# The last block's end: own product and x put into the accumulators, one instruction a tile behind the weights' products

## The chip, the cores and the metric

The kernel runs on one core of a Trainium2 chip. The metric is the time of the kernel on the device in microseconds (us). Times of single instructions come from one profiled execution.

## What is computed

One layer of a graph network over 4096 nodes of 256 features, after a layer norm with relu, added to its input:

```python
h = jnp.maximum(_layernorm(x, axis=-1), 0.0)          # x: 4096 x 256
deg = jnp.sum(adj, axis=1, keepdims=True) + 1e-05     # adj: 4096 x 4096
out = (adj / deg) @ h @ W_neigh.T + b_neigh + h @ W_self.T + b_self
x = x + jax.nn.relu(out)
```

All is float32.

## The kernel before

The rows of the result are made in Q = 8 blocks of 512 rows (4 tiles of 128). For each block the adjacency matrix comes in U = 16 units of 256 columns, 512 KB each, so S = 128 units in all. The engines run through the units in one fixed order, written out by hand: lists such as `own_at` and `weigh_at` say after which unit each piece of other work is done. Semaphores carry what one engine waits for from another, and each engine works through its own queue in order.

Float32 operands are split into a high and a low part, and a product is three matmuls (high x high, low x high, high x low). For each unit ScalarE writes the high part (L307), VectorE the low part (L424) and, for most units, adds the unit to a running total of the degrees (L440), and TensorE multiplies (L652, and L668 to L670 at the end of a block) into two banks of PSUM, one for each half k of the features. Blocks alternate between banks 0, 1 and banks 2, 3 (`MAIN`). The last block, number 7, uses banks 2 and 3.

For each block there is also:

- the own product h @ W_self (`own_product`, L702): 24 matmuls of 256 columns into banks 4 and 5 (`SMALL`), two tiles a bank. VectorE adds the biases and writes it to the buffer `own` (`take_own`, L528), which the profile calls `shared`.
- the degrees: VectorE folds the total (L449), transposes it (L472) and sums runs (L478). TensorE joins the partitions by a small product with `fold` (`sum_degrees`, L714), and four short VectorE instructions (`degrees`, L512 to L519) make the degree in `deg[:, 0]` and its reciprocal in `deg[:, 1]`.
- the product with W_neigh: ScalarE writes the high part `p_hi` of the two accumulators (`product_high`, L353), VectorE the low part `p_lo` (`product_low`, L505), and TensorE does 24 matmuls of 256 columns (`weigh`, L724; for the last block `weigh_last`, L738 and L743, into banks 4, 5, 0, 1, one tile a bank, called `TAIL`).
- the end: result of the weights' product times the reciprocal degree, plus `own`; relu; plus x; store.

In the last block TensorE closes half k=0 over units 126 and 127 (`close_last(0)`, L684 to L686, 12 matmuls), then does the degree matmul, then half k=1, then `weigh_last`. There each half is done with all high products of the four tiles first (L738) and the four low products behind them (L743). Behind it VectorE joins the four tiles (L613), and for tile 0 ScalarE does the relu (L384) and GpSimd the addition of x (L299), while VectorE does both in one instruction for tiles 1, 2 and 3 (L618). SyncE issues the stores of tiles 0, 1 and 3 (L222), ScalarE that of tile 2 (L387).

Of the kernel before, what the change touches and what calls it, by code (L numbers as in the profile page):

```python
# [5 lines left out]
P = 128  # L6
ALU = mybir.AluOpType
# [11 lines left out]
UI = 4  # L19
# [3 lines left out]
def gnn_layer(nc, x, adj, wn, ws, bn, bs, out):  # L23
# [51 lines left out]
    with ExitStack() as ctx:  # L75
# [3 lines left out]
        def sem(name):  # L79
            return ctx.enter_context(nc.semaphore(name))  # L80
# [83 lines left out]
        s_joined = sem("rows_joined")  # L164
        s_relu = sem("relu_ready")
        s_final = sem("rows_final")
        s_last = sem("last_rows_joined")
        s_tail = [sem(f"last_rows_final{b}") for b in range(UI)]
        s_out = sem("out_stored")

# [2 lines left out]
        SUMMED = 7  # L173

        TAIL = [4, 5, 0, 1]

        block = ctx.enter_context(nc.Block())

        @block.sync
        def _(sp):  # L180
            def load_x(p):
                sp.dma_start(x_sb[:, 2 * p:2 * p + 2, :], x[:, 2 * p:2 * p + 2, :]).then_inc(s_x[p], 16)

            def load_unit(s):
                q, u = order[s]
                if s >= RAW:
                    old = s - RAW
                    if old == 0:
                        sp.wait_ge(s_used, 1)
                    else:  # L190
                        sp.wait_ge(s_hi, old)
                        sp.wait_ge(s_lo, old)
                    if by_vector[old]:
                        sp.wait_ge(s_add, vector_added[old])
                sp.dma_start(adj_raw[:, s % RAW, :, :], adj[q, u, :, :, :]).then_inc(s_raw[s % RAW], 16)

            def store_rows(q):
                rows = slice(q * UI, (q + 1) * UI)
                sp.wait_ge(s_final, 16 * q + 16)
                sp.dma_start(out[:, rows, :], x_sb[:, rows, :]).then_inc(s_out, 16)  # L200

            sp.dma_start(x_sb[:, 0, :], x[:, 0, :]).then_inc(s_x[0], 16)
            for s in range(S):
                load_unit(s)
                if s in (2, 3, 4):
                    load_x(s)
                if s >= 7 and s % 2 == 1 and (s + 3) // 2 < PAIRS:
                    load_x((s + 3) // 2)
                if s == 9:
                    sp.dma_start(w_raw[:, :, 0, :], wn).then_inc(s_w, 16)  # L210
                if s == 11:
                    sp.dma_start(w_raw[:, :, 1, :], ws).then_inc(s_w, 16)
                if s == 13:
                    sp.dma_start(b_raw[:, 0, :], bn.broadcast_to([P, F])).then_inc(s_b, 16)
                    sp.dma_start(b_raw[:, 1, :], bs.broadcast_to([P, F])).then_inc(s_b, 16)
                for q in range(Q - 1):
                    if s == min(weigh_at[q] + 13, S - 1):
                        store_rows(q)
            for b in (0, 1, 3):
                row = slice((Q - 1) * UI + b, (Q - 1) * UI + b + 1)  # L220
                sp.wait_ge(s_tail[b], 1)
                sp.dma_start(out[:, row, :], x_sb[:, row, :]).then_inc(s_out, 16)  # L222
            sp.wait_ge(s_out, 16 * (Q - 1 + UI))

        @block.gpsimd
        def _(pool):
# [57 lines left out]
            for s in range(S):  # L284
# [9 lines left out]
                for q in range(Q):  # L294
                    if s == weigh_at[q] + 9 and q < Q - 1:
                        add_x(q)
            row = (Q - 1) * UI
            pool.wait_ge(s_relu, Q)
            nc.gpsimd.tensor_tensor(x_sb[:, row, :], x_sb[:, row, :], own[:, 0, :], ALU.add).then_inc(s_tail[0], 1)  # L299

        @block.scalar
        def _(act):
# [61 lines left out]
            for s in range(1, S):  # L364
                split_unit(s)
                for p in range(1, PAIRS):
                    if s == make_at[p]:
                        make_h(p)
                    if s == split_at[p]:
                        split_h(p)  # L370
                if s == 28:
                    act.wait_ge(s_w, 32)
                    nc.scalar.activation(w_hi[:, :, :, :], w_raw[:, :, :, :], ACT.Copy).then_inc(s_whi, 1)
                for q in range(Q):
                    for n in range(16):
                        if s == move_at[q] + n // 2:
                            move_squares(q, n)
                    if s == product_at[q]:
                        product_high(q)
                    if s == weigh_at[q] + 8:  # L380
                        relu(q)
            product_high(Q - 1)
            act.wait_ge(s_last, 1)
            nc.scalar.activation(own[:, 0, :], own[:, 0, :], ACT.Relu).then_inc(s_relu, 1)  # L384
            act.wait_ge(s_tail[2], 1)
            row = slice((Q - 1) * UI + 2, (Q - 1) * UI + 3)
            nc.scalar.dma_start(out[:, row, :], x_sb[:, row, :]).then_inc(s_out, 16)  # L387

        @block.vector
        def _(dve):  # L390
# [130 lines left out]
            def take_own(q):  # L521
                if q == 0:
                    dve.wait_ge(s_bsum, 1)
                else:
                    dve.wait_ge(s_final, 16 * q)
                for n in range(2):
                    dve.wait_ge(s_own, 2 * q + n + 1)
                    taken = nc.vector.tensor_tensor(own[:, 2 * n:2 * n + 2, :],  # L528
                                                    banks[:, SMALL[n], :].rearrange("p (t f) -> p t f", t=2),
                                                    b_sum[:, :, :].broadcast_to([P, 2, F]), ALU.add)  # L530
                taken.then_inc(s_owned, 1)

# [71 lines left out]
            fold_sums(Q - 1)  # L604
            flip_sums(Q - 1)
            sum_runs(Q - 1)
            degrees(Q - 1)
            product_low(Q - 1)
            dve.wait_ge(s_owned, Q)
            dve.wait_ge(s_rdeg, Q)  # L610
            for t in range(UI):
                dve.wait_ge(s_weighed, 2 * (Q - 1) + t + 1)
                nc.vector.scalar_tensor_tensor(out=own[:, t, :], in0=banks[:, TAIL[t], 0:F], scalar=deg[:, 1, t:t + 1],  # L613
                                               in1=own[:, t, :], op0=ALU.mult, op1=ALU.add).then_inc(s_last, 1)
            for t in range(1, UI):
                row = (Q - 1) * UI + t
                dve.wait_ge(s_last, t + 1)
                nc.vector.scalar_tensor_tensor(out=x_sb[:, row, :], in0=own[:, t, :], scalar=0.0, in1=x_sb[:, row, :],  # L618
                                               op0=ALU.max, op1=ALU.add).then_inc(s_tail[t], 1)

        @block.tensor
        def _(pe):
# [69 lines left out]
            def own_product(q):  # L692

                pe.wait_ge(s_ht, 16 * q + 16)
                if q == 0:
                    pe.wait_ge(s_wlo, 1)
                else:
                    pe.wait_ge(s_joined, q)
                for t in range(UI):
                    for k in range(KC):  # L700
                        for n, (part, w) in enumerate(((0, w_hi), (0, w_lo), (1, w_hi))):
                            last = nc.tensor.matmul(banks[:, SMALL[t // 2], (t % 2) * F:(t % 2 + 1) * F], ht[:, part, t, k, :],  # L702
                                                    w[:, k, 1, :], start=(k == 0 and n == 0), stop=(k == KC - 1 and n == 2))
                    if t % 2 == 1:
                        last.then_inc(s_own, 1)

# [21 lines left out]

            def weigh_last():

                pe.wait_ge(s_owned, Q)
                pe.wait_ge(s_plo, 2 * (Q - 1) + 1)
                for k in range(KC):
                    if k == KC - 1:
                        pe.wait_ge(s_phi, 2 * Q)
                    for t in range(UI):
                        for n, w in enumerate((w_hi, w_lo)):
                            nc.tensor.matmul(banks[:, TAIL[t], 0:F], p_hi[:, k, t * P:(t + 1) * P], w[:, k, 0, :],  # L738
                                             start=(k == 0 and n == 0), stop=False)
                    if k == KC - 1:  # L740
                        pe.wait_ge(s_plo, 2 * Q)
                    for t in range(UI):
                        last = nc.tensor.matmul(banks[:, TAIL[t], 0:F], p_lo[:, k, t * P:(t + 1) * P], w_hi[:, k, 0, :],  # L743
                                                start=False, stop=(k == KC - 1))
                        if k == KC - 1:
                            last.then_inc(s_weighed, 1)

# [4 lines left out]
            for s in range(1, S - 2):  # L752
# [4 lines left out]
                for q in range(Q):  # L757
# [3 lines left out]
                        weigh(q)  # L761
                    if q < Q - 1 and s == degrees_at[q]:
                        sum_degrees(q)
            close_last(0)
            sum_degrees(Q - 1)
            close_last(1)
            weigh_last()

# [32 lines left out]
```

## Time and profile before

| | |
|---|---|
| median of 3 runs | 412.75 us (411.62 to 413.25) |
| time of the profiled execution | 410.01 us |
| its span, first to last instruction | 408.2 us |
| TensorE busy with matmuls | 401.6 us, 98% of the span |
| VectorE busy | 357.7 us, 88% |
| ScalarE busy | 256.6 us, 63% |
| granted TensorE clock | 1.00 |

The span and all times below are of the profiled execution, counted from its first instruction. The median is of other runs, and its level isn't quite that of the profiled one. PE is TensorE's matmuls and PEld its weight loads, DVE is VectorE, ACT is ScalarE, POOL is GpSimd, SP is SyncE. A "q" behind an engine's name means its queue, which issues a transfer. The time a matmul takes in such a row includes its way through the array, so consecutive matmuls overlap, and the distance of their starts is their pace.

### The profile page before, as it was taken

The page shows a single profiled execution, that of the slowest core. Times are in us where ns is not written, and L with a number is a line of the kernel's source. Part 1 is how long each engine was busy: PE and PEld are TensorE (multiplying, and loading weights), DVE is VectorE, ACT ScalarE, POOL GpSimd, SP SyncE. Part 2 cuts the span into 40 slices and gives each one's busy share as a digit, 9 for nine tenths or more (in the row PEclk, how much of TensorE's full clock was granted, in tenths as well). Part 3 has the DMA queues.
Part 4 walks back from the last instruction along what each step waited for, and adds up shares of the span by engine and source line. Part 5 has one row for each costly group of instructions (what it writes and reads, how often), then busy time and mean ns, then how long its engine had stood idle before and what let it go on. Part 6 is the DMA issues. An engine that isn't in the chain of part 4 may idle for free.

```text
span 408.2 us, 5645 instructions
## 1 busy us (share of the span) xinstructions
PE 401.6 (98%) x1941; PEld 338.3 (83%) x1941; DVE 357.7 (88%) x478; ACT 256.6 (63%) x329; POOL 78.2 (19%) x112
## 2 busy tenths in 40 slices
PE   8999999999999999999999999999999999999995
PEld 5888888888888888888888888888888888888884
DVE  6899999999999699797899897599979889589954
ACT  5787666739932479545938866492985667397501
POOL 4567776500000020000010010001001000000000
PEclk9999999999999999999999999999999999999999
DMA  8999999987988569987778789478885898836211
GB/s 311 406 304 345 297 337 278 266 237 212 281 254 226 145 213 215 366 241 197 257 180 289 215 218 322 170 207 192 225 337 177 198 313 234 258 131 206 52 53 51
DMA packets 28652, 96.05 MB, mean 235 GB/s; under 512 B 3152, under 2 KB 4688, under 8 KB 28624
## 3 DMA queue, kind: packets, MB, share of 16 engines
q1 hardware_dynamic: 22864, 75.77, 52.4%
q0 software_dynamic: 5328, 19.40, 25.0%
q10 hardware_dynamic: 432, 0.52, 0.4%
q8 instruction: 15, 0.25, 0.3%
q14 instruction: 13, 0.11, 0.1%
HBM read 87.82 MB, written 4.19 MB: 225 GB/s over the span
## 4 chain that ended last, share of the span: by engine, by line
PE 97%; DVE 1%; DMA 1%; ACT 0%; issue 0%; DVEq 0%
PE banks L652 79%; PE banks L702 6%; PE banks L724 5%; PE banks L668 2%; PE banks L669 2%; PE banks L670 2%; PE banks L629 1%; DMA x_sb<-x_in 1%; PE banks L684 0%; PE banks L738 0%; PE banks L685 0%; PE banks L686 0%; DVE shared L613 0%; PE banks L714 0%; DVE stats L393 0%; PE banks L743 0%
## 5 line engine op out<-in xcount | busy, mean ns | idle before, releaser
L424 DVE TENSOR_TENSOR adj_lo<-adj_raw,adj_hi 128x1024 fp32r<-128x1024 f32 x127 | 154.1, 1216 | 19.7 <-ACT adj_hi L307 19.3
L307 ACT ACTIVATE adj_hi<-adj_raw 128x1024 fp32r<-128x1024 f32 x127 | 133.8, 1059 | 52.2 <-PE banks L652 43.8
L652 PE MATMUL banks<-adj_hi,h_hi 128*128 128x512 f32 x472 | 127.6, 392 | 0.0
L652 PE MATMUL banks<-adj_hi,h_lo 128*128 128x512 f32 x472 | 126.2, 389 | 0.0
L652 PE MATMUL banks<-adj_lo,h_hi 128*128 128x512 f32 x472 | 126.1, 389 | 0.0
L440 DVE TENSOR_TENSOR total<-total,adj_raw 128x1024 f32<-128x1024 f32 x90 | 109.7, 1218 | 0.0
L341 ACT ACTIVATE ht<-shared 32x512 fp32r<-32x512 f32 x128 | 80.7, 631 | 43.1 <-DVE shared L499 24.2
L652 PEld LDWEIGHTS banks<-adj_hi,h_lo 128*128 128x128 f32 x472 | 88.6, 188 | 18.7
L652 PEld LDWEIGHTS banks<-adj_lo,h_hi 128*128 128x128 f32 x472 | 88.6, 188 | 18.4
L652 PEld LDWEIGHTS banks<-adj_hi,h_hi 128*128 128x128 f32 x472 | 87.2, 188 | 17.4 <-issue 0.5
L258 POOL DMA_DIRECT2D total<-adj_in x12 | 10.3, 857 | 119.0 <-PE banks L652 119.0
L353 ACT ACTIVATE p_hi<-banks 128x512 fp32r<-128x512 f32 x16 | 9.0, 595 | 37.5 <-PE banks L724 21.3
L702 PE MATMUL banks<-w_hi,ht 128*128 128x256 f32 x128 | 24.3, 283 | 0.0
L310 ACT ACTIVATE shared<-x_sb,shift,rstd 128x256 f32<-128x256 f32 x32 | 17.5, 592 | 10.3 <-POOL shift L237 8.2
L505 DVE TENSOR_TENSOR p_lo<-banks,p_hi 128x512 fp32r<-128x512 f32 x16 | 10.4, 682 | 15.3 <-ACT p_hi L353 15.3
L246 POOL DMA_DIRECT2D shared<-adj_in x12 | 10.5, 878 | 59.9 <-PE banks L652 49.8
L702 PEld LDWEIGHTS banks<-w_hi,ht 128*128 128x128 f32 x128 | 20.5, 191 | 0.3
L702 PE MATMUL banks<-w_lo,ht 128*128 128x256 f32 x64 | 18.1, 283 | 0.0
L233 POOL TENSOR_TENSOR rstd<-rstd,consts 128x2 f32<-128x2 f32 x14 | 17.5, 1247 | 1.1
L272 POOL DMA_DIRECT2D x_sb<-shared x7 | 7.1, 1014 | 53.2 <-ACT shared L357 53.2
L724 PE MATMUL banks<-w_hi,p_lo 128*128 128x256 f32 x56 | 15.8, 283 | 0.0
L724 PE MATMUL banks<-w_lo,p_hi 128*128 128x256 f32 x56 | 15.8, 283 | 0.0
(74 smaller groups left out, 312.5 us busy)
## 6 DMA issues: line engine op xcount, KB each, us to landing
adj_raw<-adj_in SPq DMA_DIRECT2D x128, 512.0 KB, 5.4
total<-adj_in POOLq DMA_DIRECT2D x16, 512.0 KB, 6.2
shared<-adj_in POOLq DMA_DIRECT2D x14, 512.0 KB, 7.8
x_sb<-x_in SPq DMA_DIRECT2D x14, 256.0 KB, 7.0
x_sb<-shared POOLq DMA_DIRECT2D x7, 512.0 KB, 7.6
rows_out<-x_sb SPq DMA_DIRECT2D x7, 512.0 KB, 3.0
rows_out<-x_sb SPq DMA_DIRECT2D x3, 128.0 KB, 1.8
x_sb<-x_in ACTq DMA_DIRECT2D x1, 256.0 KB, 4.3
```

The costliest lines, as they stand in the source:

```text
L233: nc.gpsimd.tensor_tensor(rstd[:, cols], rstd[:, cols], consts[:, 1, :], ALU.pow).then_inc(s_rstd, 1)
L246: pool.dma_start(total_dma[:, q, :, :], adj[q, u, :, :, :], accum_op=ALU.add).then_inc(s_dadd[q], 16)
L258: pool.dma_start(total[:, q % 2, :, :], adj[q, n, :, :, :], accum_op=ALU.add).then_inc(s_pre[q % 2], 16)
L307: nc.scalar.activation(adj_hi[:, s % RING, :, :], adj_raw[:, s % RAW, :, :], ACT.Copy).then_inc(s_hi, 1)
L310: return nc.scalar.activation(slot, x_sb[:, t, :], ACT.Relu, bias=shift[:, t:t + 1], scale=rstd[:, t:t + 1])
L341: nc.scalar.activation(ht[feats, :, :, :, rows].rearrange("p l t k r -> p l (t k) r"), shared[rows, 0:low + 1:low, :].rearrange("p l (n f) ...
L424: nc.vector.tensor_tensor(adj_lo[:, r, :, :], adj_raw[:, s % RAW, :, :], adj_hi[:, r, :, :].bitcast(F32), ALU.subtract).then_inc(s_lo, 1)
L440: nc.vector.tensor_tensor(total[:, q % 2, :, :], total[:, q % 2, :, :], adj_raw[:, s % RAW, :, :], ALU.add).then_inc(s_add, 1)
L505: nc.vector.tensor_tensor(p_lo[:, k, :], banks[:, MAIN[q % 2][k], :], p_hi[:, k, :].bitcast(F32), ALU.subtract).then_inc(s_plo, 1)
L652: done = nc.tensor.matmul(banks[:, MAIN[q % 2][k], :], m[:, j, k * P:(k + 1) * P], part[:, r, a, :], start=(j == 0 and stage == 0), stop=F ...
L702: last = nc.tensor.matmul(banks[:, SMALL[t // 2], (t % 2) * F:(t % 2 + 1) * F], ht[:, part, t, k, :], w[:, k, 1, :], start=(k == 0 and n = ...
L724: last = nc.tensor.matmul(banks[:, SMALL[t // 2], (t % 2) * F:(t % 2 + 1) * F], m[:, k, cols], w[:, k, 0, :], start=(k == 0 and n == 0), s ...
```

## The change

The value of a tile's row is relu(w / deg + own) + x, where w is the product with W_neigh and own the own product with the biases. This is the same as max((w + deg * (own + x)) / deg, x). In the last block the changed kernel works by the second form:

- The own product is made in the four banks of `TAIL`, one tile each, and taken from there.
- VectorE adds x to `own` for all four tiles in one instruction, ahead of `degrees`.
- The degree matmul moves in front of `close_last(0)`.
- `own` times the degree is written into the accumulators of the four tiles: tiles 0 and 1 by ScalarE, 2 and 3 by VectorE (the seeds).
- The weights' products add to them. In each half they are ordered by tile, so that a tile's low product stands directly behind its two high ones.
- One VectorE instruction a tile multiplies by the reciprocal degree and takes the maximum with x. The relu of ScalarE and the addition of GpSimd are gone.
- SyncE stores tiles 0 and 2, ScalarE tiles 1 and 3.

```diff
+        def own_place(q, t):
+            return banks[:, TAIL[t], 0:F] if q == Q - 1 else banks[:, SMALL[t // 2], (t % 2) * F:(t % 2 + 1) * F]
...
-            for b in (0, 1, 3):
+            for b in (0, 2):
                 row = slice((Q - 1) * UI + b, (Q - 1) * UI + b + 1)
                 sp.wait_ge(s_tail[b], 1)
                 sp.dma_start(out[:, row, :], x_sb[:, row, :]).then_inc(s_out, 16)
...
-            row = (Q - 1) * UI
-            pool.wait_ge(s_relu, Q)
-            nc.gpsimd.tensor_tensor(x_sb[:, row, :], x_sb[:, row, :], own[:, 0, :], ALU.add).then_inc(s_tail[0], 1)
...
+            act.wait_ge(s_above, 1)
+            act.wait_ge(s_deg, 3 * Q)
+            act.wait_ge(s_owned, Q)
+            for t in (0, 1):
+                seeded = nc.scalar.activation(banks[:, TAIL[t], 0:F], own[:, t, :], ACT.Copy, scale=deg[:, 0, t:t + 1])
+            seeded.then_inc(s_seed[0], 1)
             product_high(Q - 1)
-            act.wait_ge(s_last, 1)
-            nc.scalar.activation(own[:, 0, :], own[:, 0, :], ACT.Relu).then_inc(s_relu, 1)
-            act.wait_ge(s_tail[2], 1)
-            row = slice((Q - 1) * UI + 2, (Q - 1) * UI + 3)
-            nc.scalar.dma_start(out[:, row, :], x_sb[:, row, :]).then_inc(s_out, 16)
+            for b in (1, 3):
+                row = slice((Q - 1) * UI + b, (Q - 1) * UI + b + 1)
+                act.wait_ge(s_tail[b], 1)
+                nc.scalar.dma_start(out[:, row, :], x_sb[:, row, :]).then_inc(s_out, 16)
...
-                    taken = nc.vector.tensor_tensor(own[:, 2 * n:2 * n + 2, :],
-                                                    banks[:, SMALL[n], :].rearrange("p (t f) -> p t f", t=2),
+                    if q == Q - 1:
+                        placed = banks[:, TAIL[2 * n]:TAIL[2 * n] + 2, 0:F]
+                    else:
+                        placed = banks[:, SMALL[n], :].rearrange("p (t f) -> p t f", t=2)
+                    taken = nc.vector.tensor_tensor(own[:, 2 * n:2 * n + 2, :], placed,
                                                     b_sum[:, :, :].broadcast_to([P, 2, F]), ALU.add)
...
             sum_runs(Q - 1)
+            dve.wait_ge(s_owned, Q)
+            nc.vector.tensor_tensor(own[:, :, :], own[:, :, :], x_sb[:, (Q - 1) * UI:, :], ALU.add).then_inc(s_above, 1)
             degrees(Q - 1)
+            dve.wait_ge(s_above, 1)
+            for t in (2, 3):
+                seeded = nc.vector.tensor_scalar(banks[:, TAIL[t], 0:F], own[:, t, :], deg[:, 0, t:t + 1], None, ALU.mult)
+            seeded.then_inc(s_seed[1], 1)
             product_low(Q - 1)
-            dve.wait_ge(s_owned, Q)
             dve.wait_ge(s_rdeg, Q)
             for t in range(UI):
+                row = (Q - 1) * UI + t
                 dve.wait_ge(s_weighed, 2 * (Q - 1) + t + 1)
-                nc.vector.scalar_tensor_tensor(out=own[:, t, :], in0=banks[:, TAIL[t], 0:F], scalar=deg[:, 1, t:t + 1],
-                                               in1=own[:, t, :], op0=ALU.mult, op1=ALU.add).then_inc(s_last, 1)
-            for t in range(1, UI):
-                row = (Q - 1) * UI + t
-                dve.wait_ge(s_last, t + 1)
-                nc.vector.scalar_tensor_tensor(out=x_sb[:, row, :], in0=own[:, t, :], scalar=0.0, in1=x_sb[:, row, :],
-                                               op0=ALU.max, op1=ALU.add).then_inc(s_tail[t], 1)
+                nc.vector.scalar_tensor_tensor(out=x_sb[:, row, :], in0=banks[:, TAIL[t], 0:F], scalar=deg[:, 1, t:t + 1],
+                                               in1=x_sb[:, row, :], op0=ALU.mult, op1=ALU.max).then_inc(s_tail[t], 1)
...
+                if q == Q - 1:
+                    pe.wait_ge(s_plo, 2 * (Q - 1))
...
             def weigh_last():
 
-                pe.wait_ge(s_owned, Q)
-                pe.wait_ge(s_plo, 2 * (Q - 1) + 1)
+                for n in range(2):
+                    pe.wait_ge(s_seed[n], 1)
                 for k in range(KC):
-                    if k == KC - 1:
-                        pe.wait_ge(s_phi, 2 * Q)
+                    pe.wait_ge(s_phi, 2 * (Q - 1) + k + 1)
                     for t in range(UI):
-                        for n, w in enumerate((w_hi, w_lo)):
-                            nc.tensor.matmul(banks[:, TAIL[t], 0:F], p_hi[:, k, t * P:(t + 1) * P], w[:, k, 0, :],
-                                             start=(k == 0 and n == 0), stop=False)
-                    if k == KC - 1:
-                        pe.wait_ge(s_plo, 2 * Q)
-                    for t in range(UI):
-                        last = nc.tensor.matmul(banks[:, TAIL[t], 0:F], p_lo[:, k, t * P:(t + 1) * P], w_hi[:, k, 0, :],
-                                                start=False, stop=(k == KC - 1))
+                        cols = slice(t * P, (t + 1) * P)
+                        for w in (w_hi, w_lo):
+                            nc.tensor.matmul(banks[:, TAIL[t], 0:F], p_hi[:, k, cols], w[:, k, 0, :], start=False, stop=False,
+                                             skip_group_check=True)
+                        if t == 0:
+                            pe.wait_ge(s_plo, 2 * (Q - 1) + k + 1)
+                        last = nc.tensor.matmul(banks[:, TAIL[t], 0:F], p_lo[:, k, cols], w_hi[:, k, 0, :], start=False,
+                                                stop=(k == KC - 1), skip_group_check=True)
...
+            sum_degrees(Q - 1)
             close_last(0)
-            sum_degrees(Q - 1)
             close_last(1)
             weigh_last()
```

## Rows read from the trace of the kernel before

**Rows 1.** The page: the span, and the chain that ended last by engine.

```profile
span 408.2 us, 5645 instructions
...
PE 97%; DVE 1%; DMA 1%; ACT 0%; issue 0%; DVEq 0%
```

**Rows 2.** Timeline of VectorE, 388 to 394: start, length, engine, line, operation, count.

```profile
388.72 1.22 DVE L440 TENSOR_TENSOR total<-total,adj_raw 128x1024 f32<-128x1024 f32 x1
389.86 1.28 DVE L528 TENSOR_TENSOR shared<-banks,b_sum 128x512 f32<-128x512 f32 x2
...
392.52 0.69 DVE L478 TENSOR_REDUCE part<-shared 128x16 f32<-128x512 f32 x1
```

**Rows 3.** Timeline of TensorE's matmuls and weight loads, 394 to 403.3.

```profile
394.34 0.19 PEld L684 LDWEIGHTS banks<-adj_hi,h_hi 128*128 128x128 f32 x1
...
397.29 0.29 PE L714 MATMUL banks<-part,fold 128*128 128x16 f32 x2
...
397.43 0.48 PE L684 MATMUL banks<-adj_hi,h_hi 128*128 128x512 f32 x1
...
400.03 0.39 PE L686 MATMUL banks<-adj_lo,h_hi 128*128 128x512 f32 x1
...
400.25 0.28 PE L738 MATMUL banks<-w_hi,p_hi 128*128 128x256 f32 x1
...
401.69 0.28 PE L738 MATMUL banks<-w_hi,p_hi 128*128 128x256 f32 x1
...
401.81 0.19 PEld L738 LDWEIGHTS banks<-w_hi,p_hi 128*128 128x128 f32 x1
...
402.64 0.64 PE L743 MATMUL banks<-w_hi,p_lo 128*128 128x256 f32 x4
```

**Rows 4.** Timeline of ScalarE and VectorE, 397 to 406; idle time before in brackets.

```profile
397.55 0.60 ACT L353 ACTIVATE p_hi<-banks 128x512 fp32r<-128x512 f32 x1 [10.00 <-PE banks L686]
397.61 0.17 DVE L512 TENSOR_TENSOR picked<-banks,in_quarter 128x16 f32<-128x16 f32 x1 [4.41 <-PE banks L714]
...
398.03 0.17 DVE L517 TENSOR_SCALAR deg<-deg 128x4 f32<-128x4 f32 x1
...
400.45 0.60 ACT L353 ACTIVATE p_hi<-banks 128x512 fp32r<-128x512 f32 x1 [2.31 <-PE banks L686]
...
401.08 0.69 DVE L505 TENSOR_TENSOR p_lo<-banks,p_hi 128x512 fp32r<-128x512 f32 x1 [2.09 <-ACT p_hi L353]
...
403.06 1.66 DVE L613 SCALAR_TENSOR_TENSOR shared<-banks,deg,shared 128x256 f32<-128x256 f32 x4 [1.29 <-PE banks L743]
403.58 0.42 ACT L384 ACTIVATE shared<-shared 128x256 f32<-128x256 f32 x1 [2.54 <-DVE shared L613]
...
404.64 1.12 DVE L618 SCALAR_TENSOR_TENSOR x_sb<-shared,x_sb 128x256 f32<-128x256 f32 x3
```

**Rows 5.** Timeline in short windows of the end, instructions and issues one by one.

```profile
404.25 0.48 DVE L613 SCALAR_TENSOR_TENSOR shared<-banks,deg,shared 128x256 f32<-128x256 f32 x1
...
404.83 0.34 SPq L222 DMA_DIRECT2D rows_out<-x_sb  x1
...
405.22 0.43 SPq L222 DMA_DIRECT2D rows_out<-x_sb  x1
...
405.34 0.41 DVE L618 SCALAR_TENSOR_TENSOR x_sb<-shared,x_sb 128x256 f32<-128x256 f32 x1
...
405.45 0.35 ACTq L387 DMA_DIRECT2D rows_out<-x_sb  x1
...
405.79 0.36 SPq L222 DMA_DIRECT2D rows_out<-x_sb  x1
```

**Rows 6.** The stores of L222 by themselves: landing of the first and the last.

```profile
DMA to landing us min/median/max: 1.7/1.7/1.7
...
DMA to landing us min/median/max: 2.0/2.0/2.0
```

**Rows 7.** Busy time by stretch: PE, PEld, DVE, ACT, POOL, clock, DMA share, GB/s.

```profile
406.80:407.20 0.40, 0.00 (x0) 0.00 (x0) 0.00 (x0) 0.00 (x0) 0.00 (x0) 1.00 1.04 343
```

More of the change, by code:

```diff
@@ L166, in gnn_layer @@
         s_final = sem("rows_final")
-        s_last = sem("last_rows_joined")
+        s_above = sem("x_added_to_last_own_rows")
+        s_seed = [sem(f"last_rows_seeded_by_{e}") for e in ("scalar", "vector")]
         s_tail = [sem(f"last_rows_final{b}") for b in range(UI)]
@@ L701, in own_product @@
                         for n, (part, w) in enumerate(((0, w_hi), (0, w_lo), (1, w_hi))):
-                            last = nc.tensor.matmul(banks[:, SMALL[t // 2], (t % 2) * F:(t % 2 + 1) * F], ht[:, part, t, k, :],
-                                                    w[:, k, 1, :], start=(k == 0 and n == 0), stop=(k == KC - 1 and n == 2))
+                            last = nc.tensor.matmul(own_place(q, t), ht[:, part, t, k, :], w[:, k, 1, :],
+                                                    start=(k == 0 and n == 0), stop=(k == KC - 1 and n == 2))
                     if t % 2 == 1:
```

## The prediction

> **What bounds the kernel now.** The page comes first: its chain of waits runs through TensorE for 97% of the span [rows 1], so nothing off TensorE counts until TensorE has its last operand. The change touches only the last block of 512 rows. So the other views are read for the final 20 us alone, engine by engine. TensorE's part [rows 3] shows work without a gap: the closing products of units 126 and 127 (L684 to L686), the degree matmul between their two halves (L714), and from 400.25 the 24 products with the weights (L738, L743). The last group of four starts at 402.64. Up to there the engine sets the time, and neither number nor width of its matmuls changes. What follows is the tail. The view of VectorE and ScalarE [rows 4] shows that VectorE begins its four joins (L613) at 403.06, which is 0.42 after the start of the matmul that completes tile 0, and the three relu-and-add (L618) at 404.64. The finer view of the end [rows 5] shows the last of these ending at 405.34 + 0.41 = 405.75, the last store issued at 405.79, and the span closing at 408.2. The tail from 403.06 on is therefore 5.1 us, of which 2.4 lie behind the last issue.
>
> **The change, part by part.**
>
> 1. The last block's own product goes to four banks instead of two, in banks 4, 5, 0 and 1. Its 24 matmuls keep their shape. The added wait is for the low half of block 6's product, made when unit 114 was processed, while the own product stands at unit 123: nine units earlier, so nothing. VectorE reads two banks in each of two instructions as before: 0.64 each [rows 2].
>
> 2. VectorE gets one more addition, own + x over 1024 elements. The nearest row of that shape is L440 with 1.22 [rows 2]. It follows the degree runs, which end at 392.52 + 0.69 = 393.21, and ends near 394.4. VectorE stands idle until 397.61 now [rows 4], so it costs nothing. Without that cover it would cost 1.2.
>
> 3. The degree matmul moves ahead of the closing products. It needs the runs of 393.21, and TensorE comes there at 394.34 [rows 3]: 1.1 to spare. Its price, 397.43 - 397.29 = 0.14, is paid there instead of in the middle. The half k=0 ends 0.14 later (ScalarE's copy at 397.7 instead of 397.55), the half k=1 when it did.
>
> 4. Degrees and seeds. The degree matmul ends near 394.7. The steps from L512 to the end of L517 take 398.20 - 397.61 = 0.6 [rows 4], so the degree stands at about 395.3. The seeds, a multiply of 256 columns into PSUM, have no row. A ScalarE instruction over 256 columns without a scale per row takes 0.42 (L384), VectorE's joins 0.48 (L613); from below nothing, from above the 512-column copies of 0.60 and 0.69 (L353, L505) [rows 4]. I take 0.48. Two on each engine are finished by 396.4, at the upper end by 396.8. ScalarE's next work is at 397.7, TensorE needs the seeds at 400.2. The cover is 0.9 us on ScalarE at the worst, so nothing on the path.
>
> 5. The weights' products are ordered by tile: high, low-weight and low-product for tile 0, then tile 1. In the rows, 12 products take 401.69 - 400.25 = 1.44, and the 8 before the last group 402.64 - 401.69 = 0.95, 0.119 each [rows 3]. Half k=1 still begins at 401.69. Now tile t is complete with the matmul that starts at 401.69 + (3t + 2) x 0.119: 401.93, 402.28, 402.64, 403.00. With the release of 0.42, VectorE may begin at 402.35, 402.70, 403.06, 403.42. Until now tile 0 was released at 403.06: 0.71 later.
>
> 6. That order needs p_lo of k=1 at the third product. VectorE makes it 401.08 to 401.77 [rows 4], and the weight load at that place (where L738 loads at 401.81) would begin 0.04 after it [rows 3]. This is the tight spot, in a stretch where all waits were met before. From below it costs nothing. From above the signal takes 0.02 longer than that, and the matmul waits for the whole load, 0.19 (as at 394.34), where a running stream starts it 0.12 after the load's start (the load at 401.81 belongs to the matmul 2 x 0.12 behind 401.69): 0.02 + 0.07, about 0.1. I take 0.05.
>
> 7. One instruction per tile instead of two, or instead of join, ScalarE relu and GpSimd addition for tile 0. The new one reads PSUM, x and a scalar per row, the form of L613. L613's pace is (404.25 - 403.06) / 3 = 0.397 and its length 0.48 [rows 4, 5]. VectorE's pace is slower than TensorE's 0.36 per tile, so the starts are 402.35, 402.75, 403.14, 403.54, and the end 404.02. With the 0.04 between end and issue (405.75 to 405.79) the last store is issued at 404.06 rather than 405.79: 1.73 earlier, or 1.68 with the 0.05 of step 6.
>
> 8. The stores. Now they are issued at 404.83, 405.22, 405.45 and 405.79 [rows 5], after the change every 0.40: near 402.9, 403.3, 403.7 and 404.1, by SP and ScalarE in turn. Both queues are free by then (an issue takes 0.34 to 0.43). The first store landed in 1.7, the last in 2.0 [rows 6]. In the full stretch the transfers ran at 343 GB/s [rows 7], so 131 KB take 0.38. Four issued within 0.96 need 3 x 0.38 = 1.15 before the last may start: 0.19 of queueing. Issued 1.19 apart they need none. So the last one's landing shortens by 0.2 (bounds 0, if the 2.0 is its own price, and 0.3, down to the first one's 1.7).
>
> By the Trainium skill (DMA: Bandwidth & Descriptors, "Anatomy of one DMA — SWDGE (gpsimd) path") a transfer takes a constant 2.0 us or so plus its bytes over 436 GB/s, an estimate of 0.30 for one store's data. By that figure the last store queues for 0.03 even now, the landing term would be 0.03, and the sum 1.7. The trace disagrees with the rate (343 GB/s), and with the constant, as the first store needed 1.7 in all.
>
> **The sum**: 1.68 + 0.2 = 1.9 us. Bounds: 1.73 - 0.1 + 0 = 1.6 and 1.73 + 0.3 = 2.03. The span of 408.2 becomes 406.3. The profiled execution took 410.01, 1.8 more than its span; it becomes 408.1. The median of the runs, 412.75, lies 2.7 above the profiled one; I leave that distance and get 410.85, or 0.46% less. About 0.5% (2.06 us) is what a measurement of this kernel can tell from no change, and the forecast ends just inside it.
>
> **Rivals.**
>
> Tile 0 isn't released early. If p_lo of k=1 came 0.7 late, or the order bought nothing for another cause, the joins would begin at 403.06 and end at 404.72. The last store would then go 1.03 earlier; with the landing term that is 1.2, and the time 411.5. For it: ScalarE and VectorE stand in a row between the last closing product and p_lo with 0.04 to spare [rows 3, 4]. Against it: that chain waits for the same matmul as before and holds the same two instructions.
>
> More than 0.5%. With no stall and a landing of 1.7, the saving is 2.03, time 410.7; a release a little shorter than 0.42 on a lightly loaded VectorE, or two queues ending their stores sooner, would carry it to 2.3, time 410.4. For it: after the change nothing queues. Against it: each of the terms is at its bound already.
>
> Slower. The degree matmul now stands before the closing products, and TensorE works in order. Were the degree runs late, all of TensorE would wait there, one for one. They are 1.1 early now. The gain is gone when they come 1.1 + 1.9 = 3.0 us later than now, and the kernel is 0.5% slower from 5.1 us on; at 5.5 us the time is 410.85 + 4.4 = 415.2. For it: the wait sits in front of 24 matmuls of the bounding engine. Against it: nothing ahead of the runs on VectorE is changed but the banks that L528 reads.
>
> The change doesn't do what it says: the end hangs on a thing that isn't moved, behind the last store. The 0.4 us from that landing (405.79 + 2.0 = 407.8) to the end of the span would be it. It follows the landing and moves along; this has no measurable chance by itself, and goes with the first rival.
>
> **How the numbers follow.** Chances: the forecast 0.70, tile 0 late or a smaller gain 0.14, more than 0.5% 0.10, slower 0.06. The three runs shown lie from 411.62 to 413.25, so a median of a few runs moves by some 0.5 us for itself. The forecast's saving of 1.9 is 0.16 short of the 0.5% mark; in two fifths of its cases the measured one passes it, 0.28, and with the 0.10 of the second rival this is 0.38 for faster. Same: the other 0.42 of the forecast and 0.14, 0.56. Slower: 0.06. The range takes in the bounds of 410.7 and 411.15, the rivals at 410.4 and 411.5, and 0.7 of measurement at either end: 409.7 to 412.2.
>
> **What would show it.** L714 starts near 394.6 and VectorE's addition ends before 394.6. ScalarE's two seeds end before 396.8, and its p_hi of k=0 begins at 397.7. The third matmul of k=1 begins 0.12 to 0.22 after the second. VectorE's first closing instruction starts near 402.4, the fourth ends near 404.1; four instructions of 0.48, none of ScalarE or GpSimd behind p_hi. The last store lands within 1.8 of its issue, and the span is 406.3. The prediction is wrong if TensorE shows a gap at L714 or ahead of the weights' products, if a seed takes over 1 us, or if the last store needs 2.0 again, which would leave 1.7.

## The result and the profile after

The changed kernel takes 408.78 us (median of 5 runs, 408.15 to 409.61). The kernel before, in 5 runs, takes 411.62. The ratio is 0.9943, with a 95% interval of 0.9924 to 0.9963: faster by 1.5 to 3.1 us. That is below the predicted range of 409.7 to 412.2, and more than the 0.46% that was forecast.

The page of the changed kernel has the span and the chain first:

```profile
span 407.0 us, 5646 instructions
...
PE 98%; DMA 1%; DVE 1%; ACT 0%; issue 0%; DVEq 0%; POOL 0%; POOLq 0%
```

The span is only 1.2 us shorter than in [rows 1], while the ratio says 2.3. TensorE's timeline shows why the two spans don't compare directly (the places of [rows 3]):

```profile
395.36 0.29 PE L726 MATMUL banks<-part,fold 128*128 128x16 f32 x2
395.50 0.48 PE L694 MATMUL banks<-adj_hi,h_hi 128*128 128x512 f32 x1
...
401.05 0.28 PE L750 MATMUL banks<-w_hi,p_hi 128*128 128x256 f32 x1
...
402.48 0.28 PE L750 MATMUL banks<-w_hi,p_hi 128*128 128x256 f32 x1
402.60 0.28 PE L750 MATMUL banks<-w_lo,p_hi 128*128 128x256 f32 x1
402.72 0.29 PE L754 MATMUL banks<-w_hi,p_lo 128*128 128x256 f32 x1
402.85 0.28 PE L750 MATMUL banks<-w_hi,p_hi 128*128 128x256 f32 x1
...
403.79 0.28 PE L754 MATMUL banks<-w_hi,p_lo 128*128 128x256 f32 x1
```

The last block's products with the weights start at 401.05, against 400.25 before. I call the time from this start to the end of the span the closing stretch. It was 408.2 - 400.25 = 7.95 us and is 407.0 - 401.05 = 5.95: 2.0 shorter. The 0.80 by which its start moved is treated further down. Half k=1 again begins 1.43 behind the start, and its third product, the tight spot of step 6, comes 0.12 behind the second, the next 0.13: a stall of 0.01 at most.

VectorE and ScalarE in the changed kernel, the places of [rows 2, 4], in order of each engine's time:

```profile
393.31 0.69 DVE L484 TENSOR_REDUCE part<-shared 128x16 f32<-128x512 f32 x1
393.92 1.22 DVE L617 TENSOR_TENSOR shared<-shared,x_sb 128x1024 f32<-128x1024 f32 x1
395.69 0.17 DVE L518 TENSOR_TENSOR picked<-banks,in_quarter 128x16 f32<-128x16 f32 x1 [0.55 <-PE banks L726]
...
396.10 0.17 DVE L523 TENSOR_SCALAR deg<-deg 128x4 f32<-128x4 f32 x1
...
396.40 0.84 DVE L621 TENSOR_SCALAR banks<-shared,deg 128x256 f32<-128x256 f32 x2
...
403.12 1.66 DVE L628 SCALAR_TENSOR_TENSOR x_sb<-banks,deg,x_sb 128x256 f32<-128x256 f32 x4 [0.55 <-PE banks L754]
```
```profile
396.36 0.88 ACT L387 ACTIVATE banks<-shared,deg 128x256 f32<-128x256 f32 x2 [8.02 <-DVE deg L523]
398.59 0.60 ACT L354 ACTIVATE p_hi<-banks 128x512 fp32r<-128x512 f32 x1 [1.35 <-PE banks L696]
```

The addition of x takes 1.22 and lies in VectorE's idle time. The seeds, two on each engine side by side, take 0.88 and 0.84. ScalarE then waits another 1.35 for the half k=0. The four closing instructions start 2.07 behind the start of the stretch, where [rows 4] have 2.81.

The end, the counterpart of [rows 5], and the landing of the last store, of [rows 6]:

```profile
404.02 0.35 ACTq L393 DMA_DIRECT2D rows_out<-x_sb  x1
...
404.41 0.33 SPq L226 DMA_DIRECT2D rows_out<-x_sb  x1
...
404.30 0.48 DVE L628 SCALAR_TENSOR_TENSOR x_sb<-banks,deg,x_sb 128x256 f32<-128x256 f32 x1
...
404.81 0.35 ACTq L393 DMA_DIRECT2D rows_out<-x_sb  x1
...
DMA to landing us min/median/max: 1.8/1.8/1.8
```

The last issue stands 404.81 - 401.05 = 3.76 behind the start, before 405.79 - 400.25 = 5.54. That is 1.78 sooner, and the store lands in 1.8 instead of 2.0. The two add up to the 2.0. The 0.4 between the landing and the end of the span is there in both.

### The profile page after: what moved, and what is told of

Read it like the earlier page. It is cut to its first block, busy times and chain, and to the rows that moved or that the text cites. A ratio compares the mean times of both kernels' runs of the same rounds, so it can differ in the third digit from the quotient of the medians.

```text
span 407.0 us, 5646 instructions
## 1 busy us (share of the span) xinstructions
PE 401.8 (99%) x1941; PEld 337.9 (83%) x1941; DVE 358.7 (88%) x478; ACT 257.1 (63%) x330; POOL 78.1 (19%) x111
## 4 chain that ended last, share of the span: by engine, by line
PE 98%; DMA 1%; DVE 1%; ACT 0%; issue 0%; DVEq 0%; POOL 0%; POOLq 0%
PE banks L662 79%; PE banks L714 6%; PE banks L736 5%; PE banks L679 2%; PE banks L678 2%; PE banks L680 2%; PE banks L639 1%; DMA x_sb<-x_in 1%; PE banks L694 0%; PE banks L695 0%; PE banks L696 0%; DVE x_sb L628 0%; PE banks L750 0%; PE banks L726 0%; PE banks L754 0%; ACT shared L311 0%
## 5 line engine op out<-in xcount | busy, mean ns | idle before, releaser
L736 PE MATMUL banks<-w_hi,p_hi 128*128 128x256 f32 x56 | 15.9, 284 | 0.1
```

## The experiments

Six kernels with an edit and four repeats were run, all but one of them timed beside the kernel before. Each is read by the same three numbers: start of the closing stretch, its length, and the ratio of the times.

**The changed kernel again.** No edit.

> The changed kernel once more. Call the closing stretch the time from the first product of the last block with the weights to the end of the span: 7.95 us in the kernel before (400.25 to 408.2), 5.95 in the changed one (401.05 to 407.0). Theory A, the whole gain is in the closing stretch and the 0.8 us by which its start moved is chance: closing stretch 5.9 to 6.0 again, its start anywhere from 400.2 to 401.4, and a ratio to the kernel before near 0.995, the two medians 2.0 us apart. Theory B, the change itself makes TensorE later upstream: the start is again near 401.05, and the ratio is nearer 0.997.

Measured: start 400.98, span 406.9, closing stretch 5.92. Time 408.75 against 411.06 (29 runs of the kernel before, 409.94 to 412.47), ratio 0.9936 (0.9921 to 0.995). Theory A holds for the stretch. The start lies near 401.05 again, as theory B said, but the ratio is not nearer 0.997: it says a little more than the 2.0 us. The kernel before, profiled again, decides on the start.

**The kernel before again**, as a kernel of its own, with a third profile of it later.

> The kernel before, once more, under a label of its own. Theory A (the start of the closing stretch moves by chance from one execution to the next): ratio 1.00 within its interval, closing stretch 7.9 to 8.0, and its start away from 400.25 by some tenths. Theory B (the later start belongs to the change): the start is 400.25 again within 0.1.

> The kernel before, one more profile. Theory A: the start of the closing stretch differs again from 400.25 by some tenths, with stray gaps of TensorE ahead of unit 60 as its cause; closing stretch 7.9 to 8.0. Theory B: start at 400.25 within 0.1.

Measured: start 400.42 and 401.75, span 408.4 and 409.7, closing stretch 7.98 and 7.95; ratio of the first 0.9994 (0.9979 to 1.0009). Theory B falls: the same kernel starts its closing stretch up to 1.5 us apart in three profiles, and the stretch itself doesn't move by more than 0.03. The rows of the third profile: a wait of TensorE near 14 us, the first own product of the kernel (L702) and the start of the closing stretch:

```profile
13.98 1.20 PE L652 MATMUL banks<-adj_hi,h_lo 128*128 128x512 f32 x4 [0.45 <-DVE h_lo L416]
...
119.63 0.28 PE L702 MATMUL banks<-w_hi,ht 128*128 128x256 f32 x1
...
401.75 0.28 PE L738 MATMUL banks<-w_hi,p_hi 128*128 128x256 f32 x1
```

In the first profile of before the first own product stands at 118.14. The distance to the closing stretch is 282.12 here and 282.11 there. So the chance had its effect before 120 us, and most of it before 20: up to there TensorE has begun 60 matmuls in the third profile and 67 in the first, at a pace of 0.23 each. The wait of 0.45 for VectorE at 13.98 is missing in the first profile. It is one of the stray gaps that were expected; what makes VectorE late there wasn't tried.

**The order alone.** The kernel before with the products ordered by tile; the two-step end stays.

```diff
                 for k in range(KC):
-                    if k == KC - 1:
-                        pe.wait_ge(s_phi, 2 * Q)
+                    pe.wait_ge(s_phi, 2 * (Q - 1) + k + 1)
                     for t in range(UI):
...
-                    if k == KC - 1:
-                        pe.wait_ge(s_plo, 2 * Q)
-                    for t in range(UI):
...
+                        if t == 0:
+                            pe.wait_ge(s_plo, 2 * (Q - 1) + k + 1)
+                        last = nc.tensor.matmul(banks[:, TAIL[t], 0:F], p_lo[:, k, cols], w_hi[:, k, 0, :],
                                                 start=False, stop=(k == KC - 1))
```

> The kernel before with only the order of the last 24 products changed: by tile, as in the changed kernel; the two-step end stays. Theory A (each step of the sum holds by itself): the first join starts 0.71 us earlier against the start of the closing stretch, the last store is issued 0.7 earlier, closing stretch 7.2 to 7.3. Rival (TensorE stalls at the low half of k=1, or the join of tile 0 waits anyway): closing stretch 7.8 to 7.95. Ratio 0.998.

```profile
402.01 0.28 PE L738 MATMUL banks<-w_hi,p_hi 128*128 128x256 f32 x1
...
404.11 1.66 DVE L613 SCALAR_TENSOR_TENSOR shared<-banks,deg,shared 128x256 f32<-128x256 f32 x4 [0.58 <-PE banks L742]
...
405.69 1.12 DVE L618 SCALAR_TENSOR_TENSOR x_sb<-shared,x_sb 128x256 f32<-128x256 f32 x3
...
406.83 0.36 SPq L222 DMA_DIRECT2D rows_out<-x_sb  x1
...
DMA to landing us min/median/max: 2.0/2.0/2.0
```

Measured: the joins start 404.11 - 402.01 = 2.10 behind the start, 0.71 earlier than in [rows 4]. The last store is issued 406.83 - 402.01 = 4.82 behind the start instead of 5.54, so 0.72 sooner, and needs 2.0 to land as before. The span is 409.2, the closing stretch 7.19, ratio 0.9984 (0.997 to 0.9998): 0.7 us in time. The order is worth what its release is worth, and the rival that TensorE stalls is out.

**The order undone.** The changed kernel with the order of before: in each half, eight high products and then four low ones behind one wait for `p_lo`.

```diff
                     for t in range(UI):
                         cols = slice(t * P, (t + 1) * P)
                         for w in (w_hi, w_lo):
                             nc.tensor.matmul(banks[:, TAIL[t], 0:F], p_hi[:, k, cols], w[:, k, 0, :], start=False, ...
-                        if t == 0:
-                            pe.wait_ge(s_plo, 2 * (Q - 1) + k + 1)
+                    pe.wait_ge(s_plo, 2 * (Q - 1) + k + 1)
+                    for t in range(UI):
+                        cols = slice(t * P, (t + 1) * P)
                         last = nc.tensor.matmul(banks[:, TAIL[t], 0:F], p_lo[:, k, cols], w_hi[:, k, 0, :], start=False, ...
```

> The changed kernel with the order of the last 24 products as before (in each half all high products, then the four low ones); seeds and the one instruction a tile stay. Theory A: VectorE's first closing instruction starts 2.8 us after the start of the closing stretch instead of 2.07, the end moves with it by 0.7: closing stretch 6.6 to 6.7, ratio 0.9965. Rival (the one instruction is all of the gain): 5.95, ratio 0.995.

```profile
401.40 0.28 PE L750 MATMUL banks<-w_hi,p_hi 128*128 128x256 f32 x1
...
404.18 1.66 DVE L628 SCALAR_TENSOR_TENSOR x_sb<-banks,deg,x_sb 128x256 f32<-128x256 f32 x4 [1.26 <-PE banks L755]
...
405.87 0.35 ACTq L393 DMA_DIRECT2D rows_out<-x_sb  x1
...
DMA to landing us min/median/max: 1.8/1.8/1.8
```

Measured: VectorE starts 2.78 behind the start, the closing stretch is 408.0 - 401.40 = 6.60, ratio 0.9967 (0.9952 to 0.9983). So the one instruction a tile, with the stores spread out, is worth 7.95 - 6.60 = 1.35 us. The last issue stands 405.87 - 401.40 = 4.47 behind the start, 1.07 sooner than before, and the store lands in 1.8. The two parts alone bring the last issue forward by 0.72 and 1.07, 1.79 in sum, where both together bring 1.78; the landing shortens only with the second. So the parts add up, and neither needs the other.

**The stores on their queues of before**, in the changed kernel.

```diff
-            for b in (0, 2):
+            for b in (0, 1, 3):
...
-            for b in (1, 3):
+            for b in (2,):
```

> The changed kernel with the stores on their queues of before: SyncE tiles 0, 1 and 3, ScalarE tile 2. Theory A (the last store lands sooner because the four are issued 0.39 apart and do not queue for the transfer engines, not because of the queue): issues still 0.39 apart, landing of the last 1.8, closing stretch 5.9 to 6.0. Rival (two stores on each queue is what shortens it): landing of the last 2.0, closing stretch 6.15.

```profile
403.97 0.35 ACTq L393 DMA_DIRECT2D rows_out<-x_sb  x1
...
404.36 0.33 SPq L226 DMA_DIRECT2D rows_out<-x_sb  x1
...
DMA to landing us min/median/max: 1.8/1.8/1.8
```

Measured: the last store, on SyncE's queue, lands in 1.8. Start 400.60, span 406.6, closing stretch 6.00, ratio 0.9952 (0.9937 to 0.9967). The split of the queues does nothing. With the same queues and issues 0.39, 0.23 and 0.34 apart, as in [rows 5] and with the order alone, the last store needs 2.0. So it is the distance of the issues that shortens the landing. That the stores queue for the transfer engines, as step 8 has it, fits this, but no run changed the size of the stores at the distances of before to show it.

**The degree matmul back between the halves**, in the changed kernel.

```diff
-            sum_degrees(Q - 1)
             close_last(0)
+            sum_degrees(Q - 1)
             close_last(1)
```

> The changed kernel with the degree matmul back between the two closing halves. The degree then stands 3.5 us after the start of the closing products instead of 0.7, the seeds come behind it, and the high half of k=0 waits on ScalarE behind two seeds of 0.4. Estimate from rows of before: degree at 398.20, seeds to 399.1, high half to 399.7, low half to 400.4 (all on the scale where the closing stretch starts at 400.25). Theory A: TensorE's third product waits about 0.1 to 0.2, and the time stays within 0.2 us of the changed kernel, so that the move of the degree matmul is worth almost nothing by itself. Rival (a wait in the closing stretch adds up over both halves): over 0.5 us longer.

```profile
399.40 0.88 ACT L387 ACTIVATE banks<-shared,deg 128x256 f32<-128x256 f32 x2 [10.74 <-DVE deg L523]
...
400.22 0.58 ACT L354 ACTIVATE p_hi<-banks 128x512 fp32r<-128x512 f32 x1
...
400.82 0.69 DVE L511 TENSOR_TENSOR p_lo<-banks,p_hi 128x512 fp32r<-128x512 f32 x1 [0.53 <-ACT p_hi L354]
...
401.60 0.36 PE L754 MATMUL banks<-w_hi,p_lo 128*128 128x256 f32 x1
401.80 0.28 PE L750 MATMUL banks<-w_hi,p_hi 128*128 128x256 f32 x1
```

Now `p_hi` of k=0 stands directly behind the seeds on ScalarE. `p_lo` is ready at 401.51, and the third product is stretched to 0.36; the next starts 0.20 instead of 0.12 behind it. The price is 0.08: start 401.37, span 407.4, closing stretch 6.03, ratio 0.9956 (0.9943 to 0.997). The move is worth some 0.1 us of the closing stretch; without it the seeds would have their cover used up.

**The last store in two halves of 64 rows**, on both queues at once, in the changed kernel.

```diff
-            for b in (0, 2):
+            for b in (0, 2, 3):
...
+                part = slice(0, P // 2) if b == 3 else slice(0, P)
...
-                sp.dma_start(out[:, row, :], x_sb[:, row, :]).then_inc(s_out, 16)
+                sp.dma_start(out[part, row, :], x_sb[part, row, :]).then_inc(s_out, 16)
...
+                part = slice(P // 2, P) if b == 3 else slice(0, P)
...
-                nc.scalar.dma_start(out[:, row, :], x_sb[:, row, :]).then_inc(s_out, 16)
+                nc.scalar.dma_start(out[part, row, :], x_sb[part, row, :]).then_inc(s_out, 16)
```

> The changed kernel with the last tile's store split by partitions, 64 rows by SyncE and 64 by ScalarE. Theory A (the landing is a fixed time behind the issue plus 0.38 us of transfer over all engines): nothing gained, closing stretch 5.9 to 6.0, as both halves share the same engines. Rival (each queue carries its own rate): 0.1 to 0.2 us shorter.

```profile
403.97 0.54 SPq L227 DMA_DIRECT2D rows_out<-x_sb  x1
403.98 0.56 ACTq L395 DMA_DIRECT2D rows_out<-x_sb  x1
...
DMA to landing us min/median/max: 2.0/2.2/2.3
```

Neither expectation was right. Half a store took 0.54 and 0.56 to issue instead of 0.33 to 0.35, and landed in 2.0 and 2.3 instead of 1.8. Start 400.22, span 406.7: closing stretch 6.48, 0.5 longer. The ratio, 0.9954 (0.9938 to 0.9971), can't tell it from the others. Two things changed at once here: a store has half the partitions, and two queues issue at the same moment. Issuing at once may be part of the price by itself: in the kernel before, the issue at 405.22 is still running when ScalarE's begins at 405.45 and takes 0.43 instead of 0.34 [rows 5]. One queue issuing a store of 64 rows alone wasn't run.

**The last tile in two halves of 128 columns**, each with its instruction and its store (ScalarE the first, SyncE the second; the stores' part of the edit isn't shown).

```diff
+                for cols in ((slice(0, F // 2), slice(F // 2, F)) if t == UI - 1 else (slice(0, F),)):
+                    nc.vector.scalar_tensor_tensor(out=x_sb[:, row, cols], in0=banks[:, TAIL[t], cols], ...
```

> The changed kernel with its last tile finished in two halves of 128 columns, each with a store of its own (all 128 rows, ScalarE the first, SyncE the second). What comes last is then a store of 64 KB: 0.19 us less transfer. VectorE needs two short instructions for one of 0.48; from the pace of 0.39 at 256 columns and 0.65 at 512, 1.0 ns a column, a half has a pace of 0.26, so the second half ends 0.13 us later than the whole did. Theory A (landing = issue + fixed time + transfer): 0.13 later and 0.19 sooner, closing stretch 5.9, the time that of the changed kernel, ratio 0.995. Rival (small stores cost more to issue and land later, as the split by rows showed with 0.54 and 2.3): closing stretch 6.2 or more.

```profile
403.37 0.60 DVE L631 SCALAR_TENSOR_TENSOR x_sb<-banks,deg,x_sb 128x128 f32<-128x128 f32 x2
...
404.00 0.33 SPq L227 DMA_DIRECT2D rows_out<-x_sb  x1
...
DMA to landing us min/median/max: 1.7/1.7/1.7
```

The last store is issued 404.00 - 400.11 = 3.89 behind the start, 0.13 later than in the changed kernel, as worked out, and lands 0.1 sooner. Span 406.1, closing stretch 5.99. The time, 408.24 (ratio 0.9942, 0.9925 to 0.996), is the lowest median, and its profile has the earliest start of all, 400.11. Against the changed kernel it can't be called faster: its closing stretch isn't shorter.

**The changed kernel a third time**, beside the halves.

> The changed kernel a third time, in the same job as the halves. Theory A: closing stretch 5.9 to 6.0; the gain against the kernel before is the 2.0 us of the closing stretch, ratio 0.995, and the start of the closing stretch lies at another place between 400.2 and 402. Theory B (the change also shortens something ahead of the closing stretch, as the two ratios of 0.9943 and 0.9936 might say): ratio below 0.994 again.

Measured: start 401.88, span 407.8, closing stretch 5.92, time 409.36 (408.52 to 410.07), ratio 0.9959 (0.9944 to 0.9974). The three ratios of the changed kernel are 0.9943, 0.9936 and 0.9959, on average 0.9946 or 2.2 us, and 2.0 us (0.9951) lies inside the first and the third interval and just outside the second, which ends at 0.995. Theory B asked for a ratio below 0.994 again and isn't supported.

## Why the prediction was right or wrong

**The saving: right in mechanism, 0.1 small.** The sum said 1.9 (1.68 for the issue, 0.2 for the landing). The closing stretch shows 1.78 and 0.2. The 0.1 lies in step 6 (0.05 for a stall, of which 0.01 at most is there), and in step 7: the release after the completing matmul is 403.12 - 402.72 = 0.40, not 0.42, and the pace (404.30 - 403.12) / 3 = 0.393, not 0.397.

**Steps 1 to 5: right, with small misses in size.** VectorE takes the last block's own product in 1.28, as before. The addition costs 1.22 and is hidden. The degree is ready 0.91 behind the start of the degree matmul (395.36 to 396.10 + 0.17), where the prediction had 0.7 (394.6 to 395.3); the cover took it in. The seeds' pair took 0.88 and 0.84, where two at the assumed 0.48 would be 0.96. ScalarE's slack behind them, 1.35, is more than the 0.9 counted for the worst case. Tile 0 is released 0.74 earlier (2.07 against 2.81), 0.71 was said.

**Step 8: the 0.2 is confirmed by its own run, the queueing behind it is argued.** With the queues of before and the issues 0.39 apart the last landing is 1.8. Some of the price is left: the first store lands in 1.7 and the last in 1.8, where step 8 had no queueing any more. The Trainium skill (DMA: Bandwidth & Descriptors, "Anatomy of one DMA — SWDGE (gpsimd) path") gives a constant of about 2.0 us and 436 GB/s for transfers that GpSimd issues. The prediction put these figures on stores that SyncE and ScalarE issue, and so had a landing term of 0.03. For these stores the rows show otherwise: 2.0 fell to 1.8 when they were spread.

**The level: the term that failed.** "The median of the runs, 412.75, lies 2.7 above the profiled one; I leave that distance and get 410.85, or 0.46% less." The 412.75 was the median of three runs. Over 29 runs the kernel before has 411.06 (409.94 to 412.47), which is 1.05 above the profiled one and not 2.7, so the level was 1.7 too high. Against 411.06 the same sum gives 409.2, and the three medians of the changed kernel are 408.78, 408.75 and 409.36. The range, moved down by the same 1.7, would be 408.0 to 410.5 and hold all three. Nor was the profiled execution a special one: in both profiles the profiled execution is 1.8 above its own span, and 1.8 or 1.9 in the other profiles here. A profiled execution was one more sample, 410.01, and I treated it as an outlier against three.

**The range and the chances.** The 0.7 us allowed for measurement was too little for three runs that themselves spread over 1.6. The forecast that the change would stay within 0.5% was thin, as it stood 0.16 us from the mark; the measured saving of 0.57% in the first comparison and 0.54% on the mean of three lies just beyond it. Between the 1.9 of the forecast and the 2.2 of the three ratios lie 0.1 of mechanism, and 0.2 that the closing stretch doesn't show and that is smaller than any of the intervals.

**The rivals.** Tile 0 not released early: excluded by the order alone. Slower through the degree matmul: VectorE had finished the runs at 393.31 + 0.69 = 394.00, 1.4 us before the degree matmul, and the closing products follow it without a gap. More than 0.5%: came true in the measured ratios, but only in part by its causes. The stall didn't come and the release was 0.02 shorter, but the landing took 1.8 and not 1.7. The closing stretch so saves 2.0 us, which is just under the mark; what carried the ratios over it is the 0.2 that no row shows and that may be chance.

## Where the start of the closing stretch varies

In twelve profiles the closing stretch starts anywhere from 400.11 to 402.01: at 400.25, 400.42 and 401.75 in the kernel before, at 401.05, 400.98 and 401.88 in the changed one, and the rest in the kernels with an edit. The first own product, at unit 40, already shows most of it: 118.14, 118.31 and 119.63, then 118.37, 118.87 and 119.69. From there to the closing stretch it is 282.1 to 282.2 in five of these six. Only the first profile of the changed kernel needs 282.68. It lost the difference around block 1: 0.2 ahead of that block's own product, 0.3 between it and the products with the weights, and 0.07 in these. ScalarE's row for the same unit in the kernel before, then in the changed one, and VectorE's and TensorE's behind it:

```profile
168.12 1.06 ACT L307 ACTIVATE adj_hi<-adj_raw 128x1024 fp32r<-128x1024 f32 x1 [3.74 <-DMA adj_raw<-adj_in]
...
184.73 1.29 DVE L528 TENSOR_TENSOR shared<-banks,b_sum 128x512 f32<-128x512 f32 x2
```
```profile
169.61 1.06 ACT L308 ACTIVATE adj_hi<-adj_raw 128x1024 fp32r<-128x1024 f32 x1 [5.00 <-DMA adj_raw<-adj_in]
...
186.22 1.28 DVE L538 TENSOR_TENSOR shared<-banks,b_sum 128x512 f32<-128x512 f32 x2
...
187.65 0.36 PE L736 MATMUL banks<-w_hi,p_hi 128*128 128x256 f32 x1
```

An adjacency unit landed later: ScalarE waited 5.00 for it instead of 3.74 and began it 1.49 later, 0.23 of which was there since the first own product. VectorE came to the own product of block 1 (L538) by the same 1.49 later than in the kernel before (L528). The weights' products of that block, which need this, began at 187.65, 11.20 behind the end of the own product's matmuls instead of 10.91. Nothing in that part was changed. The other two profiles of the changed kernel need 55.0 us between the first two own products, as the kernel before does, where this one needs 55.2. The chain is read from the rows; what made the transfer late wasn't tried and stays open.

## What to carry to other kernels

Read a tail from the last point where the bounding engine is still at full pace, and compare that stretch between kernels. Here it repeated within 0.03 us for the same kernel and gave 2.0 us, where spans and three-run medians moved by over 1 us by chance. When partial results leave by several stores, complete them one after another at the pace of the engine that finishes them: ordering the last products by tile gave 0.7 us here and folding the final steps into one instruction, with the stores spread out, 1.3, and they added up. For a time in absolute terms, take the level from all executions there are, the profiled one too, and allow the spread of single runs.

## What the runs showed of the hardware

Stores of 128 partitions by 1 KB took 0.33 to 0.36 to issue when no other issue ran into them. Issued 0.39 apart, the first landed in 1.7 and the last in 1.8; with the last three issues 0.23 and 0.34 apart the last landed in 2.0, in all three profiles of the kernel before. A store of half the columns (128 partitions by 512 bytes) took 0.33 and 1.7. Two stores of 64 partitions by 1 KB, issued 0.01 apart by two queues, took 0.54 and 0.56 to issue and 2.0 and 2.3 to land; how much of this is the shape and how much the issuing at once isn't separated. A seed of 256 columns with a scale per partition into PSUM costs 0.44 on ScalarE and 0.42 on VectorE in a pair.
